# One projection per head with rows exchanged by transfers inside SBUF, tokens quantised earlier, and fillers among the projections

### Which function is being tuned?

```python
# tokens: xn = x * rsqrt(mean(x*x)); xq = round(xn * 127/max|xn|) / (127/max|xn|)
# proj = xq @ ternary(weight).T ; h = [class, proj] + pos ; layernorm ; then attention of layernorm(.)*scale+bias:
c_q = h @ w_down_q.T
c_kv = h @ w_down_kv.T
q = (c_q @ w_up_q.T).reshape(b, s, H, DH).transpose(0, 2, 1, 3)      # H = 16 heads, DH = 64, s = 37
k = (c_kv @ w_up_k.T).reshape(b, s, H, DH).transpose(0, 2, 1, 3)
v = (c_kv @ w_up_v.T).reshape(b, s, H, DH).transpose(0, 2, 1, 3)
q = _apply_rope_subspace(q, DR)
k = _apply_rope_subspace(k, DR)
scores = jnp.einsum('bhqd,bhkd->bhqk', q, k) * scale
attn = jax.nn.softmax(scores, axis=-1)
out = jnp.einsum('bhqk,bhkd->bhqd', attn, v)
# out @ w_out.T + residual ; layernorm ; router ; experts (w1: 32 x 257 x 1024, w2: 32 x 1025 x 256)

def _apply_rope_subspace(x, d_rope):
    e, o = (xr[..., 0::2], xr[..., 1::2])
    rot = jnp.stack([e * cos - o * sin, e * sin + o * cos], axis=-1).reshape(xr.shape)
```

### What was edited?

One projection, a swap of rows, and a new order.

Each head pair is projected once, with 128 output rows in the heads' own order: two matmuls a pair instead of eight. ScalarE copies query and key out of PSUM into one of six slots in SBUF. Two transfers, issued by SyncE, copy the even rows of the slot to the odd rows of its second part and the other way round. VectorE multiplies the slot by the tables in one instruction over 1184 columns, and GpSimd adds its two parts in one instruction over 592 columns and 128 partitions. The block-diagonal keys and their zeroing go; scores are formed for each head by itself, 32 matmuls of 37 columns a tile instead of 16 of 74. Tile 3 is quantised before the first latents and tile 4 right behind, VectorE doing the latter. The values of the first four images are formed ahead of the fifth tile's scores instead of behind them. TensorE runs extra matmuls that nobody reads (keep_busy) among the projections.

```diff
-        k_bd = [scr1[:, 4736 * h:4736 * (h + 1)].rearrange("p (m i n) -> p m i n", m=NM, i=2) for h in range(2)]
+        rot = [scr1[:, 4736 * h:4736 * (h + 1)].rearrange("p (m u n) -> p m u n", m=NM, u=2) for h in range(2)]
...
-        wuq_sb = scr2[:, 0:H * 96].rearrange("p (m i n) -> p m i n", m=NM, i=2)
-        wuk_sb = scr2[:, 1536:1536 + H * 96].rearrange("p (m i n) -> p m i n", m=NM, i=2)
-        q_rot = [scr2[:, 3072 + 2368 * h:3072 + 2368 * (h + 1)].rearrange("p (m n) -> p m n", m=NM) for h in range(2)]
+        wuq_sb = scr2[:, 0:H * DH].rearrange("p (m n) -> p m n", m=NM)
+        wuk_sb = scr2[:, H * DH:2 * H * DH].rearrange("p (m n) -> p m n", m=NM)
+        turns = [scr2[:, lo:lo + 4 * HN].rearrange("p (j n) -> p j n", j=2)
+                 for lo in (2048, 3232, 4416, 5600, 7808, 8992)]
         tokw_sb = scr2[:, 5440:5440 + KC * D]
...
-        products = [scr2[:, 7808:7808 + 2 * HN], scr2[:, 8400:8400 + 2 * HN], scr2[:, 9584:9584 + 2 * HN], r_ot[:, :]]
-        products = [a.rearrange("p (j n) -> p j n", j=2) for a in products]
-        rope = [products[0:2], products[2:4]]
-        cq = scr2[:, 8992:8992 + B * S]
+        cq = r_ot[:, :]
...
+        def turned(t):
+            return bank[2 if t == 3 else 4 + t % 2]
+
+        def proj(t):
+            return bank[3 if t == 3 else 6 + t % 2][:, 0:D]
+
...
 
+            for n in range(2 * NM):
+                sp.wait_ge(s_raw, n + 1)
+                slot = turns[n % TURNS]
+                for h in range(2):
+                    sp.dma_start(slot[1 - h:128:2, 1, :], slot[h:128:2, 0, :]).then_inc(s_swap[n % TURNS], 16)
...
             sp.dma_start(r_av[:, :], wvo).then_inc(s_av, 16)
 
-            sp.wait_ge(s_sc, 2 * NT)
...
 
-            def zero_k(half, done):
-                pool.memset(k_bd[half][0:64, :, 1, :], 0.0).then_inc(done, 1)
-                pool.wait_ge(done, 1)
-                pool.memset(k_bd[half][64:128, :, 0, :], 0.0).then_inc(done, 1)
...
             pool.memset(ckv[:, 0:12, S:64], 0.0).then_inc(s_pool0, 1)
 
             def rotate(half, m):
 
                 n = half * NM + m
-                if n == NM:
-                    pool.wait_ge(s_proj, TD)
                 if n:
-                    pool.wait_ge(s_rot, rotated(n - 1))
-                a, b = rope[n % 2][0][:, 0, :], rope[n % 2][0][:, 1, :]
-                pool.wait_ge(s_prod, 2 * n + 1)
-                pool.tensor_tensor(q_rot[half][:, m, :], a, b, ALU.add).then_inc(s_rot, 1)
-                a, b = rope[n % 2][1][:, 0, :], rope[n % 2][1][:, 1, :]
-                pool.wait_ge(s_prod, 2 * n + 2)
-                for i in range(2 - half * (m % 2)):
-                    if i:
-                        pool.wait_ge(s_rot, rotated(n) - 1)
-                    p = slice(64 * i, 64 * i + 64)
-                    pool.tensor_tensor(k_bd[half][p, m, i, :], a[p, :], b[p, :], ALU.add).then_inc(s_rot, 1)
+                    pool.wait_ge(s_rot, n)
+                pool.wait_ge(s_prod, n + 1)
+                a, b = (turns[n % TURNS][:, j, :].rearrange("p (u n) -> p u n", u=2) for j in range(2))
+                pool.tensor_tensor(rot[half][:, m, :, :], a, b, ALU.add).then_inc(s_rot, 1)
 
             def normalise(t):
                 pool.wait_ge(s_rs, t + 1)
@@ -413,22 +400,21 @@
                 pool.wait_ge(s_pn, t + 1)
...
-            zero_k(1, s_kbz1)
-            rsqrt(2, rr[:, 0:6], vars2[:, 0:6])
-            rsqrt(3, xr_s[:, 3:5], xv[:, 3:5])
+            rsqrt(2, xr_s[:, 3:5], xv[:, 3:5])
+            rsqrt(3, rr[:, 0:6], vars2[:, 0:6])
             for m in range(NM):
                 rotate(0, m)
-                if m == 3:
-                    pool.wait_ge(s_rot, rotated(3))
+                if m == 0:
+                    pool.wait_ge(s_rot, 1)
                     rsqrt(4, rr[:, 6:10], vars2[:, 6:10])
             rotate(1, 0)
             for t in range(4):
-                rotate(1, 2 * t + 1)
-                pool.wait_ge(s_rot, rotated(NM + 2 * t + 1))
+                rotate(1, t + 1)
+                pool.wait_ge(s_rot, NM + t + 2)
                 normalise(t)
-                if t < 3:
-                    rotate(1, 2 * t + 2)
+            for m in range(5, NM):
+                rotate(1, m)
+            pool.wait_ge(s_rot, 2 * NM)
 
             for t in range(4, NT):
...
             act.activation(tokw_r, tokw_sb, ACT.Relu, bias=relu_shift).then_inc(s_wrl, 1)
+            square_sum(4)
             xq_out(0)
             xq_out(1)
             act.wait_ge(s_xm, 1)
             act.wait_ge(s_xt, 1)
             act.activation(xq[:, 0, :], x_sb[2], ACT.Identity, bias=minus_magic).then_inc(s_xq, 1)
             xq_out(2)
-            square_sum(4)
 
...
                 act.activation(cq[:, half * HN:(half + 1) * HN], bank[6][:, 0:HN], ACT.Copy).then_inc(s_ce, 1)
+
+            def up_out(half, m):
+
+                n = half * NM + m
+                act.wait_ge(s_up, n + 1)
+                if n >= TURNS:
+                    act.wait_ge(s_rot, n - TURNS + 1)
+                act.activation(turns[n % TURNS][:, 0, :].rearrange("p (u n) -> p u n", u=2),
+                               psum[:, 2 * (n % 2):2 * (n % 2) + 2, 0:HN], ACT.Copy).then_inc(s_raw, 1)
 
...
 
+            round_x(3)
             z_out_first()
+            xq_out(3)
             cq_out(0)
             ckv_copies(0)
-            round_x(3)
-            xq_out(3)
-            round_x(4)
+            up_out(0, 0)
             xq_out(4)
-            norm_out(0, 3)
+            for m in range(1, 5):
+                up_out(0, m)
             z_out_second()
+            up_out(0, 5)
+            up_out(0, 6)
             cq_out(1)
             ckv_copies(1)
+            up_out(0, 7)
             ckv_out(0)
+            for m in range(3):
+                up_out(1, m)
+            norm_out(0, 3)
             norm_out(3, 5)
             exps(0)
+            up_out(1, 3)
             exps(1)
+            up_out(1, 4)
             probs_out(0)
             exps(2)
+            up_out(1, 5)
             probs_out(1)
             exps(3)
+            up_out(1, 6)
             probs_out(2)
+            up_out(1, 7)
             probs_out(3)
-            exps(4)
-            for b in range(4):
-                z_even_out(0, b)
+            z_even_out(0, 0)
+            z_even_out(0, 1)
+            z_even_out(0, 2)
+            z_even_out(0, 3)
             z_even_out(0, 4)
             z_odd_out(4)
+            exps(4)
+            z_even_out(0, 5)
+            z_odd_out(5)
             exps(5)
             probs_out(4)
-            for b in range(5, HB):
+            for b in range(6, HB):
                 z_even_out(0, b)
                 z_odd_out(b)
             exps(6)
...
-                if t == 3:
+                if t == 4:
...
-                    last = tr(bank[4 + t % 2][:, :].bitcast(bf16)[:, c * 128:(c + 1) * 128],
+                    last = tr(turned(t)[:, :].bitcast(bf16)[:, c * 128:(c + 1) * 128],
...
-                if t == 3:
-                    pe.wait_ge(s_ce, 2)
-                    pe.wait_ge(s_cd, 1)
+                if t == 4:
+                    pe.wait_ge(s_ce, 1)
...
-                    last = mm(bank[6 + t % 2][:, 0:D], xqT[:, t % 2, c, :], tokw_q[:, c, :],
+                    last = mm(proj(t), xqT[:, t % 2, c, :], tokw_q[:, c, :],
...
-            def up(half, m):
+            def up(half, m, fill=0):
+                n = half * NM + m
+                if n == 0:
+                    pe.wait_ge(s_wup, 16)
+                    pe.wait_ge(s_wm, 1)
+                if n == 1:
+                    pe.wait_ge(s_tok, 4)
+                if n >= 2:
+                    pe.wait_ge(s_raw, n - 1)
+                keep_busy(fill, 2 * (n % 2))
                 for u, w in enumerate((wuq_sb, wuk_sb)):
-                    n = (half * NM + m) * 2 + u
-                    if n == 0:
-                        pe.wait_ge(s_wup, 16)
-                        pe.wait_ge(s_wm, 1)
                     if m == 0:
                         if u and not half:
                             pe.wait_ge(s_cd, 1)
                         else:
                             pe.wait_ge(s_ce, 2 * half + u + 1)
-                    if n >= 2:
-                        pe.wait_ge(s_prod, n - 1)
                     rhs = ckv[:, half * HB:(half + 1) * HB, 0:S] if u else cq[:, half * HN:(half + 1) * HN]
-                    for j in range(2):
-                        for i in range(2):
-                            last = mm(bank[2 * u + j][64 * i:64 * i + 64, 0:HN], w[:, m, i, 32 * j:32 * j + 64], rhs,
-                                      start=True, stop=True)
-                    last.then_inc(s_up, 1)
+                    last = mm(bank[2 * (n % 2) + u][:, 0:HN], w[:, m, :], rhs, start=True, stop=True)
+                last.then_inc(s_up, 1)
 
             def scores(t):
                 half = t // 4
-                pe.wait_ge(s_rot, rotated((half + 1) * NM - 1))
-                if half:
```

(212 more changed lines are left out.)

### What does the profiler show before the change?

One profiled execution on the slowest core, in us unless ns is written; L12 is line 12 of the kernel. 1 busy time (PEld: TensorE's weight loads), 2 busy tenths in 40 slices (PEclk: granted clock), 3 DMA queues, 4 the chain that ended last, 5 costly groups with the idle time before them and its releaser, 6 DMA issues.

```text
span 290.2 us, 4974 instructions
## 1 busy us (share of the span) xinstructions
PE 246.7 (85%) x2048; PEld 141.3 (49%) x2048; DVE 109.6 (38%) x241; ACT 69.5 (24%) x136; POOL 68.5 (24%) x79
## 2 busy tenths in 40 slices
PE   0388997999999999999999798989686589489974
PEld 0366553656666665455752444453162155065452
DVE  2778579499966403535630221120020023020012
ACT  4762661403336443322131101010100100000100
POOL 8152587879931300110305000000000000000000
PEclk9999999999999999999999999999699799689999
DMA  6999430000000599911709999999999999999922
GB/s 221 422 407 410 163 155 2 0 3 2 0 2 0 190 416 411 400 66 15 282 2 323 413 364 384 408 379 407 392 407 401 380 407 403 379 404 412 387 84 90
DMA packets 19748, 75.39 MB, mean 260 GB/s; under 512 B 976, under 2 KB 1776, under 8 KB 19472
## 3 DMA queue, kind: packets, MB, share of 16 engines
q1 hardware_dynamic: 19248, 74.72, 66.7%
q10 hardware_dynamic: 480, 0.39, 0.4%
HBM read 74.06 MB, written 0.66 MB: 257 GB/s over the span
## 4 chain that ended last, share of the span: by engine, by line
PE 43%; DMA 27%; SPq 11%; DVE 9%; POOL 4%; issue 3%; ACT 2%; DVEq 0%; POOLq 0%
DMA w_ring<-in_w 25%; PE psum L858 6%; SPq L274 5%; PE psum L795 5%; PE psum L1103 4%; SPq L287 3%; PE psum L849 3%; PE psum L872 3%; PE psum L1133 3%; PE psum L712 3%; DMA tab<-in_tables 2%; DVE w_ring L1276 2%; PE psum L1041 2%; PE psum L816 2%; SPq L279 2%
## 5 line engine op out<-in xcount | busy, mean ns | idle before, releaser
L1103 PE MATMUL psum<-w_ring,r_av 128*32 128x512 f32 x256 | 34.8, 678 | 13.5 <-DMA w_ring<-in_w 13.5
L1518 DVE COPY r_p<-psum 128x512 f32<-128x512 f32 x16 | 11.1, 691 | 82.8 <-PE psum L1124 82.8
L690 ACT ACTIVATE r_p<-psum 128x512 f32<-128x512 f32 x16 | 9.4, 597 | 114.3 <-PE psum L1103 107.2
L1133 PE MATMUL psum<-w_ring,r_p 128*32 128x256 f32 x512 | 30.0, 381 | 1.2 <-DMA w_ring<-in_w 1.2
L712 PE MATMUL psum<-tab 128*128 128x256 f32 x96 | 27.4, 422 | 0.2 <-DVE r_ot L1276 0.2
L1103 PEld LDWEIGHTS psum<-w_ring,r_av 128*32 128x32 f32 x256 | 7.7, 117 | 35.1 <-issue 19.5
L712 PEld LDWEIGHTS psum<-tab 128*128 128x128 f32 x96 | 18.7, 209 | 11.3 <-issue 8.4
L1133 PEld LDWEIGHTS psum<-w_ring,r_p 128*32 128x32 f32 x512 | 16.0, 109 | 14.0 <-issue 5.5
L1276 DVE TENSOR_TENSOR w_ring<-psum,tab 128x592 f32<-128x592 f32 x24 | 18.2, 770 | 8.6 <-PE psum L795 8.5
L795 PE MATMUL psum<-w_ring 128*64 128x296 f32 x128 | 19.3, 422 | 1.9 <-DVE w_ring L1276 1.9
L858 PE MATMUL psum<-r_ot,r_av 128*128 128x296 f32 x64 | 19.7, 435 | 0.4 <-ACT r_ot L589 0.4
(11 more groups left out here) (168 smaller groups left out, 333.6 us busy)
## 6 DMA issues: line engine op xcount, KB each, us to landing
w_ring<-in_w SPq DMA_DIRECT2D x27, 2048.0 KB, 22.7
w_ring<-in_w SPq DMA_DIRECT2D x4, 1536.0 KB, 19.0
w_ring<-in_w SPq DMA_DIRECT2D x4, 512.0 KB, 11.0
r_z<-in_w SPq DMA_DIRECT2D x1, 2048.0 KB, 7.6
r_av<-in_x SPq DMA_DIRECT2D x4, 384.0 KB, 4.7
w_ring<-in_wup SPq DMA_DIRECT2D x1, 1536.0 KB, 10.8
r_av<-in_wvo SPq DMA_DIRECT2D x1, 1536.0 KB, 6.5
w_ring<-in_tokw SPq DMA_DIRECT2D x1, 768.0 KB, 7.3
```

What stands on the lines that cost most here:

```text
L1103: last = mm(bank[b0 + n][32 * j:32 * j + 32, :], stage[:, g, 128 * c + 32 * j:128 * c + 32 * j + 32], w1_ring[:, GE * g + j, c * HID + n * ...
L1133: last = mm(bank[3][32 * j:32 * j + 32, 0:D], hT[:, k, 32 * j:32 * j + 32], w2_ring[:, GE * g + j, k * D:(k + 1) * D], start=False, stop=( ...
L1518: v.tensor_copy(hT[:, 4 * k:4 * k + 4, :].rearrange("p k n -> p (k n)"), bank[2][:, :]).then_inc(s_the, 1)
```

### How fast was the old version?

| what | value |
|---|---|
| time, median of 3 runs | 292.09 us (291.44 to 293.12) |
| the profiled execution: its own time, its span | 292.05 us, 290.2 us |
| busy over the span: TensorE, VectorE, ScalarE, GpSimd | 85%, 38%, 24%, 24% |
| granted TensorE clock, mean | 0.97 of full |
| 28 to 57 us: TensorE, VectorE, ScalarE, GpSimd busy | 27.44, 18.69, 13.61, 20.27 us |
| 57 to 81 us: the same | 23.49, 22.26, 5.13, 20.89 us |
| 81 to 98 us: the same | 16.76, 10.79, 8.81, 4.08 us |
| 150 to 290 us: TensorE busy, share of transfer engines, GB/s | 114.49 us, 0.92, 354 |

### What did the forecast say?

A chain through several engines up to the last scores was taken to bound the kernel. Savings of 4.5, 1.5 and 3 less about 1 us, together 8 from 292.1, less 0.5 for collisions, gave 284.5 us, range 278 to 291.

### What happened to the run time?

Slower: a run takes 4.0% more time than it did.

With the change the kernel takes 303.34 us (301.68 to 305.71, 4 runs) against 291.98 us before: 11.4 us slower, ratio 1.0395 with a 95% interval of 1.036 to 1.0431.

The account below looks back on a forecast made before the run.

Parts of the forecast that it names:

- the price of a pair in the first half: Up to the first scores: product 1.3 to 1.5 us, sum 1.3 to 1.6 on GpSimd, paced at 1.5 us a pair.
- The strongest way to slower: Swaps, product and sum run slower, GpSimd over 2 us a pair, score tiles 1 us longer: 297 us; slower had chance 0.13.
- issue and landing: On one pair's way, between copy and product: issue and swap about 2.8 us, by the 2.0 us of a stored 256 KB.
- what is saved up to the last scores reaches the end: Behind the last scores: experts' weights follow at the transfer engines' pace, so the chain's saving reaches the end nearly whole.
- The first two stretches: To the first scores, 52 to 53 us, 4.5 saved; then to the fifth tile's scores, 22 us, 1.5 saved.
- The last stretch: Last scores, 80.58 to 94.98 us before: values and fillers leaving save 3 us, twice as many score matmuls give back about 1.

### Why was the prediction wrong?

It said 284.5 us, faster than 291.98; the kernel takes 303.34 us, slower by 11.4.

- **The main cause: VectorE's product and GpSimd's work hold each other up.** The change made VectorE multiply a slot in SBUF by a table in SBUF, where it had multiplied PSUM by the table. Alone the product takes 1.38 us and the sum 1.43; side by side the product takes up to 2.62 and the sum about 2.5, once 3.76, the normalising 3.08 instead of 1.20, and the power for four columns' inverse square roots 2.04 instead of 1.02. With the product replaced by an instruction over the same 1184 columns that reads SBUF once, all sums fell to 1.43 to 1.47 us and the kernel to 295.07 us: 8.3 us of the 11.4. The Trainium skill, SBUF — State Buffer, section Who interferes with whom, states that "A DVE instruction with two SBUF inputs contends with a GpSimd instruction that reads SBUF" (DVE is VectorE). The traces agree, by the durations just given. With one of the product's inputs in PSUM, as before the change, GpSimd's sums over 128 rows stayed at 810 to 825 ns beside the products. The kernel before had shown the hold-up too: beside a VectorE sum with both inputs in SBUF, three normalisings took 1.38 to 1.41 us, the other five 1.20.
- **The step that failed first** is the price of a pair in the first half: 1.3 to 1.5 us for the product and 1.3 to 1.6 for the sum, taken from rows in which the product reads PSUM and does not hold up the sum, and paced at 1.5 us a pair. Each engine's own price was right when alone. The last pairs came 2.5 us apart, and the first scores at 61.63 us, where 52 to 53 had been put and 57.16 measured before; some 1.9 us of this start belong to one late transfer of the traced execution. The strongest way to slower did name product and sum running slower beside each other, but gave slower a chance of 0.13 and put it at 297 us: it counted 2 us and more a pair, and not the normalising and the inverse square roots that stall as well.
- **The transfers were priced right one by one** (about 2.8 us for issue and landing; 0.5 and 2.1 us in the trace, the first 3.95 to land) **and counted once.** In the trace they stand on the chain three times: at the first pair, behind the second latents, at the last pair. Leaving them out took 4.0 us off the kernel with the change, and leaving out both them and the second input took it to 290.02 us, 13.3 us off.
- **That what is saved up to the last scores reaches the end** was right in kind, shown on a loss: in the traces the last scores come 13.0 us later, the first expert's matmul 13.2, the end of the span 13.7.
- **The first two stretches come out near the forecast without these two costs**: against 52 to 53 us for the first scores and some 74.5 for the fifth tile's, the run with the product replaced and the transfers kept has 53.40 and 77.96, the run without both 53.04 and 75.54.
- **The last stretch was forecast with the wrong sign.** From the fifth to the eighth tile's scores 14.4 us before were to become 12.4, since four images' values and some fillers (3 us of TensorE's work) left it and twice as many score matmuls gave back 1. They became 16.4, and stayed so with both costs removed. The score matmuls were not the reason: a tile takes 0.80 us at the full clock, against 1.19 to 1.23 before. The 3 us counted TensorE's work as if nothing else set the pace. Before, TensorE was busy for 13.76 of 14.00 us there, at a granted clock of 1.00; with the change it idles 0.52 us for VectorE's subtraction and 2.52 for GpSimd's normalising, and runs at 0.50. Putting the sixth tile's exponentials ahead of the values on ScalarE left 15.95 us; fourteen fillers ahead of the stretch raised the clock to 0.65, left 15.95 us and made the kernel 3.1 us slower. Putting the removed work back into the stretch was not run, and how much is the clock and how much the order of the work stays open.
- **The fillers among the projections**, of which the forecast made nothing in particular, are worth nothing that shows: without them the kernel took 303.01 us. That the fourth and fifth tiles are quantised earlier was not run by itself.

### What carries over to other kernels?

When an operand moves from PSUM to SBUF, ask what GpSimd does at that time. Here a VectorE product with both inputs in SBUF (1.38 us alone) and a GpSimd sum beside it (1.43) took up to 2.62 and about 2.5 us, so the pair is priced nearer to the two durations added than to the longer one. Look at least, median and most of a line and not at its mean alone, since 1592 ns hid 1.38 and 2.62 us. Ask also whether work that is moved out of a stretch was what kept TensorE from waiting there. And count a longer way once for every place where the order of the work makes the pipeline start anew.

### What did the hardware show that was not expected?

- The stall reaches small instructions as well: a GpSimd power over 128x4 elements took 2.04 us beside a product and 1.02 with the instruction of one SBUF input in the product's place. Without the transfers, five products ran in a row and held one sum for 6.37 us; GpSimd did not get in between them by turns.
- Scores as 64 records of 64 rows and 37 columns take 0.80 us at the full granted clock and 1.25 at 0.50; 32 records of 128 rows and 74 columns took 1.19 to 1.23 us at the full clock before. At the same clock, halving the rows and columns of a matmul and doubling their number was no loss.
